# Normalising the attention sums by DMA repacking instead of TensorE transposes

## The chip, the cores and the metric

The kernel runs on one core of one Trainium2 chip. The metric is the device time of one execution in microseconds. Three runs of the kernel before gave 1624.6 us (median; 1623.39 to 1630.55).

## The reference

One transformer layer over x (16 sequences of 512 rows, 256 channels), float32. What is computed, cut to what matters here:

```python
x = x + tanh(g_xattn[0]) * xattn(layernorm(x), ctx)      # 16 heads of 16 channels
# xattn, for each head:
att = where(causal, q @ k.T * scale, -inf);  y = softmax(att) @ v        # self, 512 keys
attc = qc @ kc.T * scale;                    y = y + softmax(attc) @ vc  # cross, 64 keys
return y_of_all_heads @ Wp + bp
x = x + tanh(g_ffn[0]) * ffn(layernorm(x))               # 16 experts, top 2, and a shared one with a convolution
```

Both softmaxes are computed as exponentials times values, with the sum of the exponentials carried as one more value column; each head's result is divided by its own sum, self and cross apart, and the two are added.

## The kernel before

All five engines have one written-out instruction stream each. The attention phase handles one sequence ("batch" b) at a time in a software pipeline: the body of batch b holds the attention of sequence b, the projections of b + 1, and the rest of b - 1 (output projection, residual, second layer norm, router). Bodies are called "pro", "first", "mid" (14 of them), "last" and "post". After the attention phase come the experts and the final combination, some 400 us that the change touches only by reusing memory.

A body has two halves c = 0, 1 (eight heads each, two groups g of four heads). Each half begins with four projection steps i (L1569), between which TensorE also makes the first maxima products of the other half, and then has 24 steps k (L1538). At each step TensorE makes one score tile into one of three "scalar" banks, ScalarE takes its exponential (L869), GpSimd masks it (L700), and "beside" work follows: products whose row maxima VectorE takes (L1199) from one of three "vector" banks. Steps of other work are placed by tables: `PREV_UNITS` (work of b - 1), `CUR_UNITS`, `NEXT_UNITS`, `ROUTE_STEPS` (L65 to L80), keyed by (c, k). Every engine takes its instructions in order, and banks are claimed in order (`claim_v`, L1303: a unit waits until VectorE has drained the one three places earlier).

TensorE multiplies the exponentials by the values (L1412 cross, L1429 self) into two banks of 128 x 512: partition 32j + r is row r (0 to 15 the result, 16 the sum) of head j of the group. ScalarE copies both to `usum` (L835). For every c, g and w ("x" cross, "s" self) TensorE then transposes the 128 x 512 tile in four pieces (`transpose_sums`, L1340), VectorE takes the reciprocal of the sums and multiplies (`normalise`, L1214 and L1216) into y and yc, and GpSimd adds yc to y (`add_cross`, L707). When all 16 heads are there, TensorE transposes y back (`transpose_output`, L1458), VectorE copies it (L1221), and the output projection runs (L1472) at steps 4 to 7 of the next body's first half.

Other lines that matter: ScalarE splits each projection into bf16 parts, the last of them `middle_part(kind, b, c, 3)` after step 1 (L824); VectorE subtracts between them (L1137); GpSimd makes the lowest part (`low_parts`, L712), which lets SP write the parts to memory (L443) and read them back as stack rows, seven DMAs for each of four pairs of heads (L456, L461), each pair when the scores have used the old one. The maxima go through memory too (`max_rows`, L469, L471). ScalarE issues the loads and stores of rows. In "post" TensorE has, beside the rest of the last batch, the products of the shared expert (`shared_units`, L1495) to fill its time.

Of the kernel before, what the change touches and what calls it, by code (L numbers as in the profile page):

```python
# [32 lines left out]
class Events:  # L33
# [23 lines left out]
    def slot(self, kind, name, ring):  # L57
# [10 lines left out]
ROUTE_STEPS = {(0, 5): ("stats", 0), (0, 6): ("stats", 1), (0, 7): ("stats", 2), (0, 8): ("stats", 3), (0, 10): "aggregate", (0, 14): "normalise", (0, 23): "max", (1, 0): "shift", (1, 2): "sum",  # L68
               (1, 3): "invert", (1, 4): "probs", (1, 5): "top", (1, 6): "index", (1, 7): "as float",
               (1, 8): "hot", (1, 9): "both", (1, 10): "weigh", (1, 13): "own rows", (1, 14): "at",  # L70
               (1, 15): "slots", (1, 16): "keep"}
ROUTE_EXP = (1, 1)
# [4 lines left out]
CUR_UNITS = {(1, 6): ("tU", 0, 1, "x"), (1, 11): ("tU", 0, 1, "s"),  # L77
             (0, 2): ("mT", 0, 1), (0, 16): ("mT", 1, 0), (1, 2): ("mT", 1, 1)}
# [4 lines left out]
def attention_phase(nc, x, ctx, g_xattn, W, x1s, g_ffn, router_w, router_bias, turned, rows, keep, ffn, scratch, out):  # L83
# [81 lines left out]
    def vector_units(kind):  # L165
# [4 lines left out]
        if prev:  # L170
            out += [("tU", 1, 1, "x"), ("tU", 1, 1, "s")]
# [4 lines left out]
        if cur:  # L176
            out += [("tU", 0, 0, "x"), ("tU", 0, 0, "s")]
# [4 lines left out]
        if cur:  # L182
            out += [("tU", 1, 0, "x"), ("tU", 1, 0, "s")]
# [10 lines left out]
    def NEXT_START(b):  # L194

        return VU.start("last" if b == B - 1 else "post" if b == B else "mid", b)

# [4 lines left out]
    YADD = Events(lambda kind: ([(1, 1)] if PARTS[kind][0] else []) + ([(0, 0), (0, 1), (1, 0)] if PARTS[kind][1] else []),  # L202
                  LB, credit=4)
# [6 lines left out]
    mscr = nc.dram_tensor("max_scratch", (KC, 2, 3, HU * T), BF16, kind="Internal").ap()  # L210

    with ExitStack() as st:
# [52 lines left out]
        recip = {w: sb(f"recip_{w}", [P, QT, HEAD_GROUP]) for w in ("x", "s")}  # L265
        y = sb("y", [P, QT, H, D])
        yc = [sb(f"yc{g}", [P, QT, HEAD_GROUP, D]) for g in range(2)]
# [42 lines left out]
        norm_step = sem("norm_step")  # L310
# [32 lines left out]
        NFIRST, NW = 8, 14  # L343

        def stack_count(pair, n):
# [14 lines left out]
                      sums=[y[:, :, :, :].rearrange("p t h d -> p t (h d)"),  # L360
# [33 lines left out]
        def _(sp):  # L394
# [78 lines left out]

            load_x(0)
# [10 lines left out]
            sp.dma_start(wp[:, :, :], W["Wp"].rearrange("(k p) c -> p k c", p=P)).then_inc(weights_in, 16)  # L485
# [13 lines left out]
            def body(kind, b):  # L499
                prev, cur, nxt = PARTS[kind]  # L500
                if cur:
                    max_rows(kind, b, 0, 1)
# [33 lines left out]
                if nxt:  # L536
                    write_parts(kind, b, 1)
                if kind == "pro":
                    read_stack(kind, b, 1, 0, width=HEAD_GROUP)
                    max_rows(kind, b, 0, 0)  # L540
                    read_stack(kind, b, 1, 2, width=HEAD_GROUP)
                elif nxt:
                    for pair in range(HU // 2):
                        if pair == 2:
                            max_rows(kind, b, 0, 0)
                        read_stack(kind, b, 1, pair)

# [21 lines left out]
        def _(pool):  # L569
# [93 lines left out]
            def split_max(kind, b, c, g):  # L663

                n = MSPLIT.upto(kind, b, (c, g))
                pool.wait_ge(vector_drained, VU.start(kind, b) - (0 if kind == "first" else 2) if (c, g) == (0, 1) else
# [36 lines left out]
            def add_cross(kind, b, c, g):  # L703
# [1634 lines left out]
```

## Time and profile before

| | |
|---|---|
| median of 3 runs | 1624.6 us |
| the profiled execution | 1628.64 us, span 1626.8 us |
| TensorE busy | 1498.8 us (92%) |
| VectorE busy | 1184.4 us (73%) |
| ScalarE busy | 854.2 us (53%) |
| GpSimd busy | 886.8 us (55%) |
| mean granted TensorE clock | 0.977 |
| DMA | 268.30 MB, mean 165 GB/s |

The busy time of an engine is the time in which one of its instructions runs; TensorE's instructions overlap, and their ends are modelled. A granted clock of 1.00 is 2.4 GHz, 0.50 is 1.2 GHz. In the views PE is TensorE, DVE VectorE, ACT ScalarE, POOL GpSimd, and SPq and ACTq are the DMA issues of SP and ScalarE.

### The profile page before, as it was taken

How to read it: one execution, taken by the hardware profiler on the slowest of the kernel's cores; microseconds unless marked ns; L12 is line 12 of the kernel's file. 1: busy time of each engine (PE TensorE's matmuls, PEld its weight loads, DVE VectorE, ACT ScalarE, POOL GpSimd, SP SyncE). 2: the span in 40 equal slices, each digit the busy share in tenths (PEclk: the TensorE clock that was granted, in tenths of full speed). 3: DMA queues.
4: the chain of work that ended last, by engine and by line, in shares of the span. 5: the costliest groups of instructions: out<-in, count | busy, mean ns of one | idle time of the engine just before them, and what ended most of it. 6: DMA issues, size and time to landing. Idle time of an engine off the chain costs nothing.

```text
span 1626.8 us, 35786 instructions
## 1 busy us (share of the span) xinstructions
PE 1498.8 (92%) x11156; PEld 953.3 (59%) x11219; DVE 1184.4 (73%) x3093; ACT 854.2 (53%) x1823; POOL 886.8 (55%) x1529
## 2 busy tenths in 40 slices
PE   4899999999999999999999999999989988888796
PEld 2456555555655555565556555555447777777564
DVE  5677787877778787877878787788544555554797
ACT  3365665666556666655666665565603322322555
POOL 2244556464655646465565656556544555655663
PEclk8999999999999999999999999999989999999999
DMA  7754544554554454555455454545735664444797
GB/s 169 194 136 123 159 150 139 171 161 139 154 160 142 137 171 137 162 155 157 137 155 167 148 156 145 159 145 161 225 135 161 217 212 145 147 136 132 233 315 251
DMA packets 190614, 268.30 MB, mean 165 GB/s; under 512 B 33049, under 2 KB 136225, under 8 KB 190433
## 3 DMA queue, kind: packets, MB, share of 16 engines
q1 hardware_dynamic: 154208, 196.35, 42.0%
q0 software_dynamic: 12960, 36.51, 6.2%
q10 hardware_dynamic: 23264, 33.19, 6.0%
q8 instruction: 94, 1.54, 0.4%
q14 instruction: 88, 0.71, 0.1%
HBM read 160.28 MB, written 105.66 MB: 163 GB/s over the span
## 4 chain that ended last, share of the span: by engine, by line
PE 71%; DVE 11%; ACT 6%; issue 4%; DMA 3%; POOL 2%; SPq 1%; DVEq 1%; another core or an unknown queue 0%; POOLq 0%; ACTq 0%
PE scalar_bank L1355 10%; PE pv_self L1429 8%; PE vector_bank L1909 8%; PE scalar_bank L1366 7%; PE vector_bank L1403 6%; PE vector_bank L1345 4%; PE vector_bank L1472 4%; PE vector_bank L1314 4%; DVE nmax L1199 3%; PE vector_bank L1400 3%; PE pv_cross L1412 3%; PE vector_bank L1445 2%; PE pv_self L1917 2%; PE scalar_bank L1896 2%; ACT q L808 2%
## 5 line engine op out<-in xcount | busy, mean ns | idle before, releaser
L1199 DVE TENSOR_REDUCE nmax<-vector_bank 128x1 f32<-128x384 f32 (+4 forms) x832 | 512.3, 641 | 87.8 <-PE vector_bank L1403 83.8
L869 ACT ACTIVATE pt<-scalar_bank 128x512 f32<-128x512 f32 x640 | 354.8, 600 | 221.5 <-PE scalar_bank L1366 217.0
L700 POOL TENSOR_SCALAR_AFFINE_SELECT pt<-pt 128x256 f32<-128x256 f32 (+1 forms) x640 | 228.7, 373 | 216.7 <-ACT pt L869 209.4
L1366 PE MATMUL scalar_bank<-stack 99*64 99x512 bf16 (+4 forms) x1280 | 282.3, 320 | 4.4 <-DMA stack<-max_scratch 2.6
L1403 PE MATMUL vector_bank<-stack 96*128 96x128 bf16 (+3 forms) x1024 | 244.0, 302 | 3.4
L1743 POOL DMA_INDIRECT rows<-pt x142 | 138.2, 973 | 124.6 <-DVE pt L1869 76.9
L1355 PE MATMUL scalar_bank<-xnT,w_qk 128*128 128x512 f32 x384 | 185.8, 609 | 1.1 <-ACT xnT L794 1.1
L1400 PE MATMUL vector_bank<-tri,ident_b 128*128 128x128 bf16 (+2 forms) x641 | 151.3, 236 | 14.0 <-DMA stack<-qk_scratch 10.1
L1429 PE MATMUL pv_self<-pt,vst 128*32 128x512 f32 (+3 forms) x2048 | 161.1, 438 | 0.1
L659 POOL DMA_INDIRECT rows<-xn,slot x128 | 131.3, 1026 | 52.9 <-issue 28.1
L1400 PEld LDWEIGHTS vector_bank<-tri,ident_b 128*128 128x128 bf16 x704 | 67.5, 97 | 151.3 <-DVE nmax L1199 79.7
L1909 PE MATMUL vector_bank<-pt 128*128 128x128 f32 x1136 | 150.9, 276 | 0.0
L712 POOL TENSOR_TENSOR parts<-q,parts 128x1600 bf16<-128x1600 f32 x30 | 96.9, 3230 | 94.9 <-ACT parts L824 94.6
L1909 PEld LDWEIGHTS vector_bank<-pt 128*128 128x128 f32 x1136 | 139.0, 193 | 0.1
L1366 PEld LDWEIGHTS scalar_bank<-stack 99*128 99x128 bf16 (+1 forms) x1280 | 102.6, 101 | 62.0 <-ACT pt L869 19.6
L808 ACT ACTIVATE q<-scalar_bank,bias 128x512 f32<-128x512 f32 (+1 forms) x128 | 75.3, 588 | 108.8 <-PE scalar_bank L1355 108.8
L1403 PEld LDWEIGHTS vector_bank<-stack 96*128 96x128 bf16 x1024 | 95.9, 99 | 50.9 <-issue 25.4
L1757 ACT ACTIVATE pt<-scalar_bank 128x256 f32<-128x256 f32 x142 | 54.8, 386 | 113.9 <-PE scalar_bank L1896 97.5
L1429 PEld LDWEIGHTS pv_self<-pt,vst 128*32 128x32 f32 x2048 | 52.4, 109 | 83.0 <-issue 61.4
L1355 PEld LDWEIGHTS scalar_bank<-xnT,w_qk 128*128 128x128 f32 x384 | 69.2, 195 | 52.4 <-issue 50.5
L1862 DVE TENSOR_TENSOR pt<-pt,vector_bank 128x128 f32<-128x128 f32 x142 | 40.2, 283 | 76.5 <-ACT pt L1764 68.1
L1137 DVE TENSOR_TENSOR q<-q,parts 128x512 f32<-128x512 f32 (+1 forms) x128 | 78.4, 613 | 20.7 <-ACT parts L817 16.5
(304 smaller groups left out, 2698.4 us busy)
## 6 DMA issues: line engine op xcount, KB each, us to landing
qk_scratch<-parts SPq DMA_DIRECT2D x31, 1200.0 KB, 4.6
stack<-qk_scratch SPq DMA_DIRECT2D x120, 192.0 KB, 3.0
pt<-rows SPq DMA_DIRECT2D x142, 132.0 KB
stack<-qk_scratch SPq DMA_DIRECT2D x248, 72.0 KB, 2.6
pt<-rows SPq DMA_DIRECT2D x16, 1024.0 KB, 6.0
stack<-qk_scratch SPq DMA_DIRECT2D x124, 128.0 KB, 3.0
stack<-qk_scratch SPq DMA_DIRECT2D x240, 36.0 KB, 2.2
xt<-in_x_dram ACTq DMA_DIRECT2D x15, 512.0 KB, 5.2
```

Source lines behind the costliest of these rows:

```text
L659: pool.indirect_dma_start(out=rows[:, :], out_offset=bass.IndirectOffsetOnAxis(ap=slot[:, i:i + 1], axis=0), in_=src[:, i % QT, :], in_off ...
L700: pool.affine_select(out=v, in_=v, compare_op=ALU.is_ge, fill=0.0, base=0, pattern=pat, channel_multiplier=-1).then_inc(masked, 1)
L808: act.activation(q32[:, cols], bank(kind, ("proj", c, i))[:, 0:cols.stop - cols.start], ACT.Identity, bias=bias[:, 2 * i + c:2 * i + c + 1 ...
L869: act.activation(dst, bank(kind, ("st", c, k))[:, :], ACT.Exp, scale=SCALE).then_inc(scalar_drained, 1)
L1199: dve.tensor_reduce(dst, src, axis=AX, op=ALU.max, negate=True).then_inc(vector_drained, 1)
L1355: last = pe.matmul(ps[:, :], wq[("q", "cq", "k")[i]][:, k, c, :], xnT[:, k, :], start=(k == 0), stop=(k == KC - 1))
L1366: return pe.matmul(out, stack[c][0:rows, head, key0:key0 + nk], stack[c][0:rows, head, q0:q0 + nq], start=True, stop=True, **kw)
L1400: pe.matmul(ps[:, 0:n * w].rearrange("p (h t) -> p h t", t=w)[:, :, qt * P:w], ident_b[:, :], tri[:, 0:n, :], start=True, stop=False, skip ...
L1403: last = pe.matmul(ps[:, i * w:(i + 1) * w], stack[c][0:STACK, h0 + i, qt * P:(qt + 1) * P], stack[c][0:STACK, h0 + i, K0:K0 + w], start=F ...
L1429: last = pe.matmul(pv_self[32 * j:32 * j + 32, kt * P:T], vst[:, kt, c, HEAD_GROUP * g + j, :], src, start=(kt == KT_ORDER[0]), stop=(kt = ...
L1743: pool.indirect_dma_start(out=self.rows[:, :], out_offset=bass.IndirectOffsetOnAxis(ap=self.xg[r][:, self.C:self.C + 1].bitcast(U32), axis=0),
L1909: last = pe.matmul(psGU[q][:, m * P:(m + 1) * P], self.staged[q][:, c, m, :], self.xT[q][:, c, :], start=(c == 0), stop=(c == KC - 1))
```

## The change

The transposes of the sums and of the result, VectorE's normalising and the copies of the result are gone. In their place, for each batch s and half c:

- ScalarE stores both groups' `usum` (cross and self, 128 x 1024 float32, 512 KB each) to a scratch tensor in memory: for c = 0 after its exponentials of steps 0 and 9 of the second half, for c = 1 at the end of the body.
- SP reads the sums alone as 128 x 64 (32 KB), and the results packed: partition 8d + h holds channel d of head h, 2 x 512 elements (512 KB).
- VectorE takes the reciprocal of the 128 x 64 tile: for c = 0 at step 15 of the second half, for c = 1 in the first projection step of the next body.
- SP writes it to memory and reads it back repeated over the 16 channels (512 KB).
- GpSimd multiplies the packed tile (128 x 1024) and adds the cross half to the self half (128 x 512) into `yT`, which the output projection reads: for c = 0 at the end of the body, for c = 1 before the mask of step 4 of the next body (in "post", once it comes there).

The output projection's weights are loaded in the new order of channels. The output projection moves to steps 8 to 11, the router's steps by one to four.

```diff
-PREV_UNITS = {(0, 1): ("yT", 0), (0, 2): ("yT", 1), (0, 4): ("wp", 0), (0, 5): ("wp", 1), (0, 6): ("wp", 2), (0, 7): ("wp", 3),
-              (0, 17): ("rT", 0), (0, 18): ("rT", 1), (0, 19): ("rT", 2), (0, 20): ("rT", 3), (0, 22): ("rl",), (1, 12): ("rk",)}
+PREV_UNITS = {(0, 8): ("wp", 0), (0, 9): ("wp", 1), (0, 10): ("wp", 2), (0, 11): ("wp", 3),
+              (0, 20): ("rT", 0), (0, 21): ("rT", 1), (0, 22): ("rT", 2), (0, 23): ("rT", 3), (1, 0): ("rl",), (1, 14): ("rk",)}
...
+SUMS_INVERTED = (1, 15)
...
-CUR_UNITS = {(1, 6): ("tU", 0, 1, "x"), (1, 11): ("tU", 0, 1, "s"),
-             (0, 2): ("mT", 0, 1), (0, 16): ("mT", 1, 0), (1, 2): ("mT", 1, 1)}
+CUR_UNITS = {(0, 2): ("mT", 0, 1), (0, 16): ("mT", 1, 0), (1, 2): ("mT", 1, 1)}
...
+            def read_sums(s, c):                       # SP
+                n = normalised(s, c)                   # 2 * s + c + 1
+                for g in range(2):
+                    sp.wait_ge(sums_stored[c][g], 16 * (s + 1))
+                if n > 1:
+                    sp.wait_ge(inverse_stored, 16 * (n - 1))
+                rows = uscr[c].rearrange("g (j r) w (k i) -> g j r w k i", r=32, i=SUM_RUN)[:, :, D, :, :, :]
+                sp.dma_start(sums[:, :], rows.rearrange("g j w k i -> (w k) (g j) i")).then_inc(sums_in, 16)
+                if n > 1:
+                    sp.wait_ge(y_added, YADD.credit + n - 1)
+                rows = uscr[c].rearrange("g (j r) w t -> g j r (w t)", r=32)[:, :, 0:D, :]
+                sp.dma_start(packed[:, :, :].rearrange("p w t -> p (w t)"),
+                             rows.rearrange("g j d x -> d (g j) x")).then_inc(packed_in, 16)
...
+            def write_inverse(s, c):                   # SP; waits for VectorE's reciprocal
+            def read_inverse(s, c):                    # SP; waits for the write, reads it repeated
...
             def body(kind, b):                         # SP
+                if prev:
+                    read_sums(b - 1, 1)
+                    write_inverse(b - 1, 1)
+                    read_inverse(b - 1, 1)
                 if cur:
                     max_rows(kind, b, 0, 1)
...
                     write_parts(kind, b, 1)
+                if cur:
+                    read_sums(b, 0)
...
                     for pair in range(HU // 2):
                         if pair == 2:
+                            if cur:
+                                read_inverse(b, 0)
                             max_rows(kind, b, 0, 0)
                         read_stack(kind, b, 1, pair)
+                        if pair == 0 and cur:
+                            write_inverse(b, 0)
...
             def mask_group(kind, b, c, g):             # GpSimd
                 for k, name in enumerate(GROUP):
+                    if k == 4 and (c, g) == (0, 0) and PARTS[kind][0]:
+                        outputs(kind, b, 1)
...
+            def outputs(kind, b, c):
+                n = normalised(b - 1 if c == 1 else b, c)
+                pool.wait_ge(packed_in, 16 * n)
+                pool.wait_ge(inverse_in, 16 * n)
+                pool.tensor_tensor(packed[:, :, :], packed[:, :, :], inverse[:, :, :], ALU.mult).then_inc(scaled, 1)
+                if c == 0 and PARTS[kind][0]:
+                    pool.wait_ge(vector_filled, VU.upto(kind, b, ("wp", QT - 1)))
+                pool.wait_ge(scaled, n)
+                pool.tensor_tensor(yT[:, c, :], packed[:, 0, :], packed[:, 1, :], ALU.add).then_inc(y_added, 1)
...
+            def store_sums(kind, b, c, g):             # ScalarE
+                act.dma_start(uscr[c, g], usum_all[:, 2 * g:2 * g + 2, :]).then_inc(sums_stored[c][g], 16)
...
+            def invert_sums(s, c):                     # VectorE
+                dve.wait_ge(sums_in, 16 * normalised(s, c))
+                dve.reciprocal(sums[:, :], sums[:, :]).then_inc(sums_inverted, 1)
...
                         if nxt:
                             subtract_part(kind, b, c, i)
+                        if prev and (c, i) == (0, 0):
+                            invert_sums(b - 1, 1)
...
             def output_projection(kind, b, t):         # TensorE
                 if t == 0:
-                    pe.wait_ge(vector_drained, VU.upto(kind, b, ("yT", KC - 1)))
+                    pe.wait_ge(y_added, YADD.upto(kind, b, 1))
...
             def shared_units(c, k):                    # "post"
                 if (c, k) == (0, 8):
                     combine.hole_gate(pe, 0)
-                if (c, k) == (0, 23):
+                if (c, k) == (1, 0):
                     combine.hole_up(pe, 0)
```

## Rows read from the trace of the kernel before

**Rows 1.** Table of stretches: stretch, its length, busy us of each engine, clock, DMA.
```profile
620.00:691.00 71.00, 69.07 (x567) 40.63 (x567) 57.03 (x155) 43.88 (x86) 41.39 (x80) 1.00 0.51 154
...
1174.00:1178.00 4.00, 2.94 (x34) 2.12 (x24) 1.86 (x6) 1.47 (x3) 1.46 (x3) 1.00 1.14 311
...
1194.00:1198.00 4.00, 3.39 (x17) 3.35 (x16) 0.49 (x2) 0.00 (x0) 2.08 (x3) 0.50 0.63 233
```

**Rows 2.** Instruction groups of TensorE: count, busy us, mean ns, idle before them.
```profile
L1345 PE MATMUL vector_bank<-ident,usum 128*128 128x128 f32 x512 | 79.5, 283 | 7.0 <-DVE nmax L1199 5.7 <-DVE yc L1216 0.8 <-issue 0.2
...
L1463 PE MATMUL vector_bank<-ident,y 128*128 128x128 f32 x128 | 19.9, 279 | 9.7 <-DVE nmax L1199 8.7 <-POOL y L707 1.0
```

**Rows 3.** ScalarE in order of time: start us, length us, line, instruction.
```profile
606.56 0.60 ACT L869 ACTIVATE pt<-scalar_bank 128x512 f32<-128x512 f32 x1 [1.23 <-PE scalar_bank L1366]
...
622.89 0.60 ACT L835 ACTIVATE usum<-pv_self 128x512 f32<-128x512 f32 x1 [1.71 <-PE pv_self L1429]
...
637.76 0.26 ACT L824 ACTIVATE parts<-q 128x64 bf16<-128x64 f32 x1
...
644.11 2.17 ACT L869 ACTIVATE pt<-scalar_bank 128x512 f32<-128x512 f32 x4 [0.49 <-PE scalar_bank L1366]
...
1175.01 0.60 ACT L835 ACTIVATE usum<-pv_self 128x512 f32<-128x512 f32 x1 [2.18 <-PE pv_self L1429]
```

**Rows 4.** Instruction groups of VectorE.
```profile
L1216 DVE TENSOR_TENSOR yc<-vector_bank,recip_x 128x256 f32<-128x256 f32 x64 | 27.2, 425 | 2.2
...
L1221 DVE COPY yT<-vector_bank 128x512 f32<-128x512 f32 x32 | 20.5, 682 | 1.6 <-PE vector_bank L1463 1.6
L1214 DVE RECIPROCAL recip_s<-vector_bank 128x16 f32<-128x16 f32 x64 | 16.3, 255 | 56.4 <-PE vector_bank L1345 41.3 <-issue 14.8
```

**Rows 5.** Instruction groups of GpSimd.
```profile
L2138 POOL TENSOR_TENSOR stack<-stack,pt 128x1024 f32<-128x1024 f32 x4 | 10.3, 2564 | 21.0 <-ACT pt L2077 20.7
L2112 POOL TENSOR_TENSOR ct<-xn 128x1020 f32<-128x1020 f32 x3 | 5.7, 1889 | 11.5 <-PE vector_bank L2255 11.5
```

**Rows 6.** GpSimd in order of time.
```profile
638.24 3.23 POOL L712 TENSOR_TENSOR parts<-q,parts 128x1600 bf16<-128x1600 f32 x1
641.42 1.62 POOL L700 TENSOR_SCALAR_AFFINE_SELECT pt<-pt 128x128 f32<-128x128 f32 x5
```

**Rows 7.** TensorE in order of time, first half of a middle batch.
```profile
639.24 1.03 PE L1472 MATMUL vector_bank<-w_p,yT 128*128 128x256 f32 x4
640.11 0.38 PE L1366 MATMUL scalar_bank<-stack 99*128 99x384 bf16 x2
...
643.69 0.38 PE L1366 MATMUL scalar_bank<-stack 99*128 99x384 bf16 x2
```

**Rows 8.** VectorE in order of time.
```profile
630.90 1.18 DVE L1137 TENSOR_TENSOR q<-q,parts 128x512 f32<-128x512 f32 x1
```

**Rows 9.** SP's DMA issues in order of time.
```profile
688.22 0.42 SPq L469 DMA_DIRECT2D max_scratch<-mT  x1
...
690.92 1.28 SPq L456 DMA_DIRECT2D stack<-qk_scratch  x3
...
694.19 2.20 SPq L456 DMA_DIRECT2D stack<-qk_scratch  x3
```

**Rows 10.** DMA issues by line: count, KB each, median us to landing.
```profile
stack<-qk_scratch SPq DMA_DIRECT2D x240, 36.0 KB, 2.2
xt<-in_x_dram ACTq DMA_DIRECT2D x15, 512.0 KB, 5.2
...
turned_rows<-xT ACTq DMA_DIRECT2D x15, 512.0 KB, 3.8
```

**Rows 11.** SP's waits: us in total, times, longest us.
```profile
SPq L471 <- DMA max_scratch<-mT: 128.2, 63, 5.6
```

**Rows 12.** TensorE in order of time, the stage after the last batch.
```profile
1180.13 5.27 PE L1472 MATMUL vector_bank<-w_p,yT 128*128 128x256 f32 x16 [0.99 <-issue]
1185.24 5.30 PE L2229 MATMUL pv_self<-xt,parts 128*128 128x512 f32 x12
1192.46 1.62 PE L1440 MATMUL vector_bank<-ident,xn 128*128 128x128 f32 x8 [1.92 <-DVE xn L1040]
```

More of the change, by code:

```diff
@@ L264, in attention_phase @@
         usum = {(w, g): usum_all[:, 2 * g + i, :] for i, w in enumerate(("x", "s")) for g in range(2)}
-        recip = {w: sb(f"recip_{w}", [P, QT, HEAD_GROUP]) for w in ("x", "s")}
-        y = sb("y", [P, QT, H, D])
-        yc = [sb(f"yc{g}", [P, QT, HEAD_GROUP, D]) for g in range(2)]
+        packed = sb("packed", [P, 2, T])
+        inverse = sb("inverse", [P, 2, T])
+        SUM_RUN = 64
+        sums = sb("sums", [P, SUM_RUN])
         yT = sb("yT", [P, KC, T])
@@ L309, in attention_phase @@
         pv_drained = sem("pv_drained")
-        norm_step = sem("norm_step")
+        sums_stored = [[sem(f"sums_stored{c}{g}") for g in range(2)] for c in range(KC)]
+        sums_in, packed_in = sem("sums_in"), sem("packed_in")
+        sums_inverted = sem("sums_inverted")
+        inverse_stored, inverse_in = sem("inverse_stored"), sem("inverse_in")
+        scaled = sem("scaled")
         masked = sem("masked")
@@ L472, in max_rows @@
                              mscr[c, g].rearrange("s (h t) -> s h t", h=HEAD_GROUP)).then_inc(m_in[c][g], 16)
+            def read_sums(s, c):
[12 more added lines that the diff above has]
+            def write_inverse(s, c):
+                n = normalised(s, c)
+                sp.wait_ge(sums_inverted, n)
+                if n > 2:
+                    sp.wait_ge(inverse_in, 16 * (n - 2))
+                sp.dma_start(iscr[c].rearrange("h w (k i) -> (w k) h i", i=SUM_RUN), sums[:, :]).then_inc(inverse_stored, 16)
+            def read_inverse(s, c):
+                n = normalised(s, c)
+                sp.wait_ge(inverse_stored, 16 * n)
+                if n > 1:
+                    sp.wait_ge(scaled, n - 1)
+                rows = iscr[c].rearrange("h w t -> h (w t)").unsqueeze(0).to_broadcast([D, HU, 2 * T])
+                sp.dma_start(inverse[:, :, :].rearrange("p w t -> p (w t)"), rows).then_inc(inverse_in, 16)
             load_x(0)
@@ L537, in body @@
                     write_parts(kind, b, 1)
+                if cur:
+                    read_sums(b, 0)
+                if cur and not nxt:
+                    write_inverse(b, 0)
+                    read_inverse(b, 0)
                 if kind == "pro":
@@ L665, in split_max @@
                 n = MSPLIT.upto(kind, b, (c, g))
-                pool.wait_ge(vector_drained, VU.start(kind, b) - (0 if kind == "first" else 2) if (c, g) == (0, 1) else
+                pool.wait_ge(vector_drained, VU.start(kind, b) if (c, g) == (0, 1) else
                              VU.upto(kind, b, ("sm", c, LAST_SM[g])))
@@ L889, in body @@
                             route_exp(b)
+                        if c == 1 and k == 0:
+                            store_sums(kind, b, 0, 0)
                         if c == 1 and k == 3:
@@ L1338, in transpose_inputs @@
                     last.then_inc(scalar_filled, 1)
-            def transpose_sums(kind, b, c, g, w):
-                ps = claim_v(kind, b, ("tU", c, g, w))
-                pe.wait_ge(pv_drained, PV.upto(kind, b, (w, c, g)) if (c, g) != (1, 1) else PV.start(kind, b) - (w == "x"))
-                for t in range(QT):
-                    last = pe.transpose(ps[:, t * P:(t + 1) * P], usum[w, g][:, t * P:(t + 1) * P], ident[:, :])
-                last.then_inc(vector_filled, 1)
             def projections(kind, b, c, which):
@@ L1543, in main @@
                         shared_units(c, k)
-                if cur:
-                    transpose_sums(kind, b, c, 0, "x")
-                    if c == 1:
-                        pv_cross_products(kind, b, 1, 1)
-                        for kt in KT_ORDER:
-                            pv_self_products(kind, b, 1, 1, kt)
-                    if c == 1 or not nxt:
-                        transpose_sums(kind, b, c, 0, "s")
+                if cur and c == 1:
+                    pv_cross_products(kind, b, 1, 1)
+                    for kt in KT_ORDER:
+                        pv_self_products(kind, b, 1, 1, kt)
             def body(kind, b):
```

112 lines of the change are left out of this document (37 added, 75 removed).

## Prediction, made before the changed kernel ran

> **What bounds the kernel now.** I read four views. First the table of stretches: in a middle batch (71 us) TensorE is busy 69.07 us, VectorE 57.0, ScalarE 43.9, GpSimd 41.4, the DMA engines half the time [rows 1]. TensorE is the bound, and whatever leaves its queue there is worth its own length, if nothing new ends later. Second the instruction groups: the 512 transposes of sums keep TensorE busy 79.5 us and have 7.0 us of idle before them, the 128 transposes of the result 19.9 and 9.7 [rows 2]. Third the order of time around one batch's end, engine by engine, which says when each step is needed. Fourth the DMA issues with their landing times and SP's waits. The reader is to see that every engine has idle time but TensorE, and that SP's chain ahead of a batch's end is long.
>
> I call T the end of the last copy of the sums (ScalarE's L835 at 622.89 ends at 623.5 [rows 3]); a batch is 71.0 us long, so the next T is 694.5.
>
> **What is removed.** TensorE: 40 transposes per batch, (79.5+19.9)/16 = 6.2 us, and with the idle in front of them (16.7/16) 7.2 us. VectorE: multiplications, as many reciprocals (0.25 each) and two copies, 8 x 0.425 + 8 x 0.25 + 20.5/16 = 6.7 us [rows 4]. VectorE isn't the bound, so that is worth nothing by itself. GpSimd loses four short additions.
>
> **What is added, and where it sits.** The second half's sums (c = 1) now go this way: stored by ScalarE (512 KB), read twice by SP (packed, and 32 KB of sums), inverted by VectorE, written by SP, read back repeated, multiplied and added by GpSimd; only then may TensorE begin the output projection, which moved from steps 4 to 7 to steps 8 to 11 of the next batch.
>
> *GpSimd in front of the projection.* GpSimd is in order. Before the product come low_parts (3.23 us, it can begin only when ScalarE's last middle part is done, which now is at 638.02 = T+14.5) and two masks (1.62 us for five, so 0.6) [rows 3, 6]. Three groups of four transposes stand before that middle part in TensorE's queue (0.62 us each by rows 2, less where they overlap; I take 0.47), so it comes at T+13.1. The product of 128x1024 and the sum of 128x512 are not in this trace at this place: 128x1020 took 1.89 and 128x1024 2.56 us [rows 5]. I take 2.3, and half of it, 1.2 (0.9 to 1.3), for the sum, and 0.2 for two hand-overs. The output is ready at T + 13.1 + 3.2 + 0.6 + 2.3 + 1.2 + 0.2 = T+20.6.
> When does TensorE want it? The score of step 8 now ends at 644.07 = T+20.6 [rows 7]. Without the four projections (0.87 apart, 3.5 us), the transposes of the result (19.9/16 = 1.2, and 9.7/16 = 0.6 idle [rows 2]) and 1.4 of sums it could be there at T+13.9; ScalarE's exponentials, four more at 0.54 us after the middle part [rows 3], hold it until about T+15.7. TensorE so waits about 5 us at the first projection and has done the four at T+24.1, where now it is at T+20.6: 3.5 us late. Behind it the other five groups of sums are gone, 5 x 79.5/128 = 3.1 us. So even with every DMA hidden a middle batch comes out 0.4 us longer: the gain is spent as a wait.
>
> *VectorE's inverse in the projection stage.* It stands behind the first subtraction (ends 632.08 [rows 8], T+8.6, then T+7.2) and waits for the sums. SP is the narrow place. Count from the exponential of step 9 in the second half, after which ScalarE stores the last sums of the first half; in the batch before it ends at 607.16 [rows 3], 16.3 us before T, 14.8 with 1.5 us of transposes gone. SP then has: that store's landing 3.8; two reads 0.7; four pairs of stack rows at 3.27 (690.92 to 694.19); the maxima's round trip 2.7 (688.22 to 690.92); writing and reading inverses 0.8 [rows 9, 10]. Sum 21.1, so SP comes to the second half's sums at T+6.3. They land 2.2 later [rows 10], the reciprocal takes 0.3 (16 elements took 0.25; no row has 64, up to the 0.68 of the 512-wide copy [rows 4]): T+8.8. Queued behind it on VectorE are the maxima and subtractions that TensorE's three banks and ScalarE's middle parts wait for. The stall is 1.6 us at least; with a store of 5.2 (as the 512 KB load) and a maxima wait 3 us longer (mean 2.0, longest 5.6 [rows 11]) it is 6.0. I take 2.8. VectorE is nearly full there, so it moves the middle part, low_parts and the output by the same. The inverse written (2.2) and read back repeated (512 KB, 3.8) is there at T+8.8+2.2+3.8 = T+14.8, at the upper bounds T+20; GpSimd asks for it at T+13.1+2.8+3.2+0.6 = T+19.7: I cost the round trip at nothing, under low_parts, and it has 5 us to spare by the one count and none by the other. The first half's inverse (step 15 of the second half) has its sums 6.1 us after step 9 ends, about when VectorE gets there: 0 to 1 us, which the banks cover.
>
> *Clock.* In the stage behind the last batch waits of 1 to 2 us bring the granted clock to 0.50 (1.2 GHz) for a while, where a middle batch has 1.00 [rows 1, 12]. A batch will now hold some 8 us of TensorE idle in one stretch of 20. Between 0 and 3.5 us a batch; I take 1.2.
> The Trainium skill (TensorE: Matmul & The Clock Gate, "Part 1: The HAM clock gate") says that the throttled level is the default and that only sustained activity releases it. By that rule each long wait for the output also costs a stretch at half speed behind it. That the level fell after short waits here agrees; no row shows it for a wait of 5 us.
>
> A middle batch: +0.4 + 2.8 + 1.2 = +4.4 us, 14 of them +62.
>
> *First batch:* only removals, -3. *Last batch of attention:* no projections cover the chain. The output comes at T + 6.3 + 2.2 + 0.3 + 2.2 + 4 + 3.7 = T+18.7 and more, against a start of the projection near T+10 (now after four more products and VectorE's yT copies); the four add 3.5, and TensorE is now at step 8 at T+15: +7, less 3 of removals, plus clock: +6.
>
> *The stage after it* has nothing but the shared expert's products to put under the chain. T is 1175.6 there, the projection starts at 1180.13 [rows 3, 12]. Now: store 3.8, sums 2.2, inverse 0.3, write 2.2, read 3.8, product and sum 3.5, hand-overs 0.5, together 16.3, so at 1191.9: +11.8. The product of L2229 that hid the statistics (1185.24, 5.3 us, between the projection and the transposes at 1192.46) now comes behind the first projection alone and hides nothing: +5.3. The next one comes ahead of the ranks instead of behind them: +5.3 again, TensorE having nothing else there. Together +22; 12 if TensorE fills some of it, 28 if the expert weights, which SP issued just before, hold the small DMAs up (the DMA engines are full from 1174 to 1178, 311 GB/s [rows 1]).
>
> Sum: 62 - 3 + 6 + 22 = +87 on the profiled execution's 1628.6 = 1716; that run lay 4 us above the median of the three shown: 1712.
>
> **Rivals.**
> A, faster: the chain is in time, step 8 finds the output ready. It needs GpSimd 5 us earlier than I count. For it: SP now idles long stretches and TensorE is full. Against: low_parts can't start before ScalarE is done. Then 15 batches at -7.2, and the last stage still +12: 1624.6 - 108 + 12 = 1529; with half of it, 1580.
> B, the GpSimd wait only: SP is early enough, no stall of VectorE, no loss of clock. 14 x 0.4 + 6 - 3 + 22 = +31: 1655. Decided by whether the sums land before T+7.
> C, heavier: the added 4 MB a batch and SP's longer queue also delay the stack rows, or the clock loses its 3.5: +8 a batch, 1624.6 + 112 + 28 = 1765.
> D, cancels: product at the low bound, stage after at 12, stall nothing: within a few us of 1624.6 only if some removed idle comes on top.
>
> **How the numbers follow.** Mine 0.50 (its own range 1685 to 1740), B 0.20, C 0.14, A 0.11, D 0.05. About 0.5% (8 us) is what a measurement of this kernel can tell from no change. Faster 0.11, same 0.05, slower 0.84. Range 1620 to 1765: it holds mine, B and D and leaves out A and C's upper half, 0.18.
>
> **What would show it.** TensorE's projection (L1472 before) idle for 4 to 8 us in front of it in each middle batch, released by GpSimd; VectorE's reciprocal with 2 to 4 us of idle per batch, released by the DMA of sums; middle period near 75 us; granted clock below 0.97; in the stage after, the projection near T+16. Wrong if the period is below 71 us, or if the projection's wait is released by a DMA (then the inverse's round trip, not GpSimd's queue, is the bound), or if the stack rows are what TensorE waits for.

## The result, and the profile after

The changed kernel takes 1906.6 us (median of 10 runs, 1897.1 to 1913.2) against 1624.9 (10 runs, 1620.6 to 1630.6): ratio 1.1725, 95% interval 1.1698 to 1.1752. Slower was predicted, +87 us; it is +282, outside the range.

The page of the changed kernel: busy time by engine, then in 40 slices the granted clock, then three groups of instructions (busy us, mean ns | idle in front of them, what ended it) and two issues of DMAs with their landing time.

```profile
PE 1498.4 (79%) x10516; PEld 924.1 (49%) x10579; DVE 1124.5 (59%) x2837; ACT 853.2 (45%) x1823; POOL 954.0 (50%) x1529
...
PEclk8999898979898898989897989989786899999899
...
L1439 PE MATMUL vector_bank<-tri,ident_b 128*128 128x128 bf16 (+2 forms) x641 | 156.2, 244 | 99.1 <-DVE nmax L1264 88.1
L1502 PE MATMUL vector_bank<-w_p,yT 128*128 128x256 f32 x256 | 95.4, 511 | 145.6 <-POOL yT L763 116.9
...
L758 POOL TENSOR_TENSOR packed<-packed,inverse 128x1024 f32<-128x1024 f32 x32 | 74.8, 2338 | 117.0 <-issue 89.2
...
qk_scratch<-parts SPq DMA_DIRECT2D x31, 1200.0 KB, 4.5
sum_scratch<-usum ACTq DMA_DIRECT2D x64, 512.0 KB, 4.5
```

Two groups of TensorE carry 245 us of idle, where the same two had 15 in the page of before: in front of the output projection (L1502), mostly released by GpSimd's output, and in front of the products that begin a bank of maxima (L1439), mostly released by VectorE's maxima. Those maxima are short operations; VectorE was late with them because it stood for something else. And 640 transposes are gone (99.4 us of TensorE by [rows 2]), yet TensorE is busy 1498.4 us against 1498.8.

One middle batch, the counterpart of [rows 1] (its first row):

```profile
640.50:726.40 85.90, 70.10 (x526) 39.44 (x529) 53.30 (x138) 43.92 (x87) 45.49 (x80) 0.90 0.61 178
```

85.9 us against 71.0, clock 0.90 against 1.00. By the count TensorE has 6.2 us less to do, and it is busy 1.0 longer, so 7.2 us have to be found. Two stretches of the same batch, each behind a wait, have most of them:

```profile
656.00:664.00 8.00, 7.36 (x29) 3.78 (x30) 6.65 (x14) 5.36 (x13) 5.68 (x8) 0.50 0.66 180
670.00:674.00 4.00, 3.39 (x15) 2.48 (x16) 0.85 (x2) 0.60 (x1) 2.23 (x7) 0.50 0.55 152
```

10.75 us of busy time at half the clock are 5.4 us lost, 5.8 with the edges of the stretches; the other 1.4 are not explained. Idle grew from 1.9 to 15.8. (The middle batches are not all alike: 71.0 to 73.1 us before, 84.5 to 90.7 in the changed kernel. Their means are 71.4 and 87.0.)

The same batch in order of time, T (end of the last copy of the sums) being 640.9. SyncE's queue, start and length of each issue:

```profile
639.89 0.54 SPq L505 DMA_DIRECT2D inverse<-inverse_scratch  x1
640.47 0.59 SPq L470 DMA_DIRECT2D max_scratch<-mT  x1
645.20 0.77 SPq L472 DMA_DIRECT2D stack<-max_scratch  x1
646.10 1.27 SPq L457 DMA_DIRECT2D stack<-qk_scratch  x3
647.41 1.83 SPq L462 DMA_DIRECT2D stack<-qk_scratch  x4
649.36 1.46 SPq L457 DMA_DIRECT2D stack<-qk_scratch  x3
650.87 1.82 SPq L462 DMA_DIRECT2D stack<-qk_scratch  x4
653.16 0.56 SPq L483 DMA_DIRECT2D sums<-sum_scratch  x1
...
658.92 0.53 SPq L505 DMA_DIRECT2D inverse<-inverse_scratch  x1
```

ScalarE, VectorE, GpSimd and TensorE:

```profile
640.89 0.33 ACTq L896 DMA_DIRECT2D sum_scratch<-usum  x1
```
```profile
648.00 0.85 DVE L1204 TENSOR_TENSOR q<-q,parts 128x512 f32<-128x512 f32 x1
655.49 0.55 DVE L1272 RECIPROCAL sums<-sums 128x64 f32<-128x64 f32 x1 [6.63 <-DMA sums<-sum_scratch]
```
```profile
644.52 2.34 POOL L758 TENSOR_TENSOR packed<-packed,inverse 128x1024 f32<-128x1024 f32 x1 [6.72 <-issue]
...
663.00 3.22 POOL L768 TENSOR_TENSOR parts<-q,parts 128x1600 bf16<-128x1600 f32 x1
666.16 0.66 POOL L749 TENSOR_SCALAR_AFFINE_SELECT pt<-pt 128x128 f32<-128x128 f32 x2
666.79 2.33 POOL L758 TENSOR_TENSOR packed<-packed,inverse 128x1024 f32<-128x1024 f32 x1
669.30 1.26 POOL L763 TENSOR_TENSOR yT<-packed 128x512 f32<-128x512 f32 x1 [0.18 <-POOL packed L758]
```
```profile
656.64 0.29 PE L1439 MATMUL vector_bank<-tri,ident_b 128*128 128x128 bf16 x1 [5.45 <-DVE nmax L1264]
...
670.61 2.07 PE L1502 MATMUL vector_bank<-w_p,yT 128*128 128x256 f32 x4 [5.99 <-POOL yT L763]
```

The last store is issued at 640.89 and lands some 4.5 us later, at about 645.4. SyncE asks for its sums at 653.16, T+12.3, because the maxima and the third and fourth pair of stack rows are ahead of them. VectorE stands 6.63 us for them (T+14.6), and TensorE, which needs the maxima behind that reciprocal, 5.45. GpSimd had stood 6.72 us at the start: the profile names no releaser ("issue"), but SyncE asks for the first half's repeated inverse at 639.89, and the product of it begins 4.6 us later. GpSimd's scatters and low_parts come late, low_parts at T+22.1, so the output is done at 670.56, T+29.7. The first four projections take 2.07 us where the same four took 1.03 [rows 7]: half the clock, right behind the 5.99 us wait.

The longest single wait is in the stage after the last batch, where T is 1415.0 (a view of SyncE and one of TensorE):

```profile
1424.50 0.52 SPq L483 DMA_DIRECT2D sums<-sum_scratch  x1
```
```profile
1444.74 2.05 PE L1502 MATMUL vector_bank<-w_p,yT 128*128 128x256 f32 x4 [28.75 <-issue]
```

SyncE asks there for the sums of the second half only at T+9.5, behind the weights of an expert and the whole chain of the first half, whose sums it had asked for at 1412.03, themselves behind the weights of two experts. The projection begins at T+29.8.

### The profile page after: what moved, and what is told of

Its sections match the earlier page's. It is cut to its first block and busy times, and to the rows that moved or that the text cites. A ratio compares the mean times of both kernels' runs of the same rounds, so it can differ in the third digit from the quotient of the medians.

```text
span 1903.0 us, 34450 instructions
## 1 busy us (share of the span) xinstructions
PE 1498.4 (79%) x10516; PEld 924.1 (49%) x10579; DVE 1124.5 (59%) x2837; ACT 853.2 (45%) x1823; POOL 954.0 (50%) x1529
## 5 line engine op out<-in xcount | busy, mean ns | idle before, releaser
L930 ACT ACTIVATE pt<-scalar_bank 128x512 f32<-128x512 f32 x640 | 350.8, 601 | 372.8 <-PE scalar_bank L1405 370.6
L1405 PE MATMUL scalar_bank<-stack 99*64 99x512 bf16 (+4 forms) x1280 | 303.8, 348 | 12.6 <-ACT pt L930 6.7
L1442 PE MATMUL vector_bank<-stack 96*128 96x128 bf16 (+3 forms) x1024 | 261.4, 318 | 6.5 <-issue 3.3
L1439 PE MATMUL vector_bank<-tri,ident_b 128*128 128x128 bf16 (+2 forms) x641 | 156.2, 244 | 99.1 <-DVE nmax L1264 88.1
L1502 PE MATMUL vector_bank<-w_p,yT 128*128 128x256 f32 x256 | 95.4, 511 | 145.6 <-POOL yT L763 116.9
L1439 PEld LDWEIGHTS vector_bank<-tri,ident_b 128*128 128x128 bf16 x704 | 71.7, 103 | 245.8 <-DVE nmax L1264 167.4
L1405 PEld LDWEIGHTS scalar_bank<-stack 99*128 99x128 bf16 (+1 forms) x1280 | 107.9, 106 | 91.9 <-issue 28.2
L1502 PEld LDWEIGHTS vector_bank<-w_p,yT 128*128 128x128 f32 x256 | 59.4, 256 | 155.7 <-POOL yT L763 118.7
L1278 DVE TENSOR_TENSOR xr<-vector_bank,xr 128x256 f32<-128x256 f32 x64 | 27.2, 425 | 181.6 <-PE vector_bank L1502 180.3
L758 POOL TENSOR_TENSOR packed<-packed,inverse 128x1024 f32<-128x1024 f32 x32 | 74.8, 2338 | 117.0 <-issue 89.2
```

The source lines that it names most:

```text
L930: act.activation(dst, bank(kind, ("st", c, k))[:, :], ACT.Exp, scale=SCALE).then_inc(scalar_drained, 1)
L1405: return pe.matmul(out, stack[c][0:rows, head, key0:key0 + nk], stack[c][0:rows, head, q0:q0 + nq], start=True, stop=True, **kw)
L1439: pe.matmul(ps[:, 0:n * w].rearrange("p (h t) -> p h t", t=w)[:, :, qt * P:w], ident_b[:, :], tri[:, 0:n, :], start=True, stop=False, skip ...
L1442: last = pe.matmul(ps[:, i * w:(i + 1) * w], stack[c][0:STACK, h0 + i, qt * P:(qt + 1) * P], stack[c][0:STACK, h0 + i, K0:K0 + w], start=F ...
L1502: last = pe.matmul(ps[:, 0:C], yT[:, k, t * P:(t + 1) * P], wp[:, k, :], start=(k == 0), stop=(k == KC - 1))
```

## The experiments

**1. A ladder from nothing to the whole change.** Each rung adds a part; the first four of them leave the attention output out of the result (a constant stands in yT), so their times are lengths only.

The first rung has the new places of the projection and of the router's steps and no chain:

```diff
-                if t == 0:
-                    pe.wait_ge(y_added, YADD.upto(kind, b, 1))
 # read_sums, write_inverse, read_inverse, store_sums, invert_sums, outputs:
+                return
```


> The changed kernel without any of the new chain: no stores, no DMAs of sums, no reciprocal, no GpSimd products; the projection multiplies a constant tile (the normalised attention output is left out). Theory A (TensorE is the bound, so removed products are worth their length): 15 batches at -7 us, the stage after about +8 by its new order: 1624.6 - 105 + 8 = 1528. Rival (VectorE or ScalarE takes over as the bound as soon as the transposes are gone): above 1570. In both the granted clock stays near 0.98.

> The same with all stores and all DMAs of sums, results and inverses, each waiting only for DMAs; no reciprocal, no GpSimd products, the projection still multiplies a constant tile. Theory A: the bytes and SP's queue cost little while nobody waits for them: within 10 us of the kernel with no chain (about 1535). Rival B (SP's longer queue and 64 MB more make the stack rows and maxima late): +4 us a batch or more, 1585 and above, with TensorE idle released by the DMAs of stack rows.

> The same with VectorE's reciprocals in their places, waiting for the sums; no GpSimd products, the projection multiplies a constant tile. Theory A (the changed kernel's trace has 5.3 to 7.5 us of idle before each reciprocal of the projection stage): +4 us of TensorE idle and 2 us of lost clock a batch, so about 90 us above the kernel with DMAs only: 1620. Rival C (the stall is hidden in the slack that VectorE got back): under 20 us, 1555.

> The same with GpSimd's products and sums too, written to a tile that nobody reads, so that only TensorE's wait for them is missing. Theory A: GpSimd is held 6.5 us at a batch's end by the inverse of the first half and works 3.7 us for each product, so low_parts comes some 12 us later than before; without the wait at the projection that shows only through masks and stack rows: +3 us a batch, 1665; the rest to 1906 (240 us, 15 us a batch with its clock) is the wait at the projection. Rival D (GpSimd's lateness costs the same by the masks and the stack rows, and the projection's wait only shows it): near 1880.

Measured (median of 10 runs for the first and last kernel, of 4 for the others), with the ratio to the kernel before, and busy TensorE and clock of each profile:

| kernel | us | ratio, 95% interval | TensorE busy | clock |
|---|---|---|---|---|
| no chain | 1624.8 | 0.999, 0.997 to 1.002 | 1435.0 | 0.977 |
| + stores and reads | 1717.2 | 1.054, 1.049 to 1.059 | 1471.8 | 0.949 |
| + VectorE's reciprocals | 1733.7 | 1.067, 1.061 to 1.071 | 1463.9 | 0.938 |
| + GpSimd's products | 1769.9 | 1.089, 1.083 to 1.094 | 1469.8 | 0.932 |
| + TensorE's wait: the change | 1906.6 | 1.173, 1.170 to 1.175 | 1498.4 | 0.902 |

Without any chain nothing is gained: the removal came out at 0. Then +92, +16, +36, +137. Against the expectations: the first rung was put near 1528, so every later level was too low as well; of the steps, the bare DMAs went the way of rival B and VectorE's reciprocals that of rival C (under 20), GpSimd's products were put at 45, and TensorE's wait at 240, where it is 137. (A rung is what its part costs on top of those below it; in another order the shares would differ.)

The same 10516 products take 63 us more busy time in the changed kernel than in the first rung. The busy column doesn't follow the clock column in between, because part of a low clock falls on idle time. Summed over slices of 1 us, busy time times the missing part of the clock, the loss is 27 us in the first rung, then 66, 70, 75, and 103 in the changed kernel (30 in the kernel before). So the clock costs 76 us more than without a chain, more than the 63; why the rest of TensorE's busy time is 13 us shorter stays open.

Where the bare DMAs cost TensorE its time, in the page of that rung:

```profile
L1400 PE MATMUL scalar_bank<-stack 99*64 99x512 bf16 (+4 forms) x1280 | 294.7, 335 | 98.5 <-DMA stack<-max_scratch 73.8
```

and SyncE's waits in it (us in total, times, longest):

```profile
SPq L472 <- DMA max_scratch<-mT: 171.7, 55, 5.9
...
SPq L481 <- DMA sum_scratch<-usum: 82.9, 14, 7.2
...
SPq L505 <- DMA inverse_scratch<-sums: 53.8, 23, 4.1
```

The maxima rows of the scores reach TensorE late. They are DMAs of SyncE too, and at the start of a batch they stand behind its waits for sums and inverses. Experiment 3 tests that.

**2. The places apart from the chain.**

```diff
-PREV_UNITS = {(0, 8): ("wp", 0), (0, 9): ("wp", 1), (0, 10): ("wp", 2), (0, 11): ("wp", 3),
+PREV_UNITS = {(0, 4): ("wp", 0), (0, 5): ("wp", 1), (0, 6): ("wp", 2), (0, 7): ("wp", 3),
... (the router's steps likewise)
```


> The kernel without the whole chain (no transposes, no stores of the sums, no normalising; a constant stands for the attention output, which is left out of the result), with the projection at steps (0,4) to (0,7) and the router's steps where the kernel before had them. With the new places the same kernel took 1624.8. Theory W (the places cost): the removed transposes and copies are worth some 5 us per batch, as the prediction had it, and the later places of the projection and of the router's steps eat them; then this kernel takes 1540 to 1570. Theory X (the removed work was filler): TensorE's own small waits for maxima, exps and masks take the place of the transposes wherever the projection stands; then it takes 1605 to 1630, and its middle period is 70 to 71.

> The kernel before with its transposes, VectorE normalising and GpSimd sums kept, but the projection at steps (0,8) to (0,11) and the router's steps at the changed kernel's places. Theory W (the places cost): at least 3 us per batch, 1670 to 1700. Theory X: the places alone cost under 1 us per batch in the middle and some 5 to 10 in the stage after the last batch, 1625 to 1645.

1568.4 us (ratio 0.963, 0.962 to 0.965) and 1687.5 (1.036, 1.035 to 1.038). Both agree with theory W: the new places cost 56 us without the transposes (1624.8 - 1568.4, on two chips; 59 by the two ratios) and 59 with them (1687.5 - 1628.6, on one chip), and the removed work is worth 60 us where they aren't moved. The zero of the first rung is these two against each other. The 60 us are less than the 99.4 of the removed transposes: with the old places TensorE is busy 80 us less (1418.8 against 1498.8) and idle 17 us more (144.9 against 128.0). Why the transposes give back only 80, and what the 17 are, stays open. In the kernel before with the new places one wait stands out, in TensorE's waits:

```profile
PE vector_bank L1327 <- issue: 20.1, 15, 1.4
```

It is the transpose of the second half's maxima at step 16, 1.3 us late in each batch. VectorE now adds up the four projections (0.42 us each) and takes their statistics four steps closer to it; that the maxima which it needs come later for this reason is the likely reading, not a tested one. Between that transpose and the one at step 2 lie 15.0 us instead of 13.2; the other three stretches of the batch gave 0.9, 0.7 and 0.3 more, together the 3.7 us of a batch (74.7 against 71.0). Of those three the cause is not shown. (The wait of 20 us in all is there in the first rung too, and in the changed kernel; with the old places it is 6.8.)

**3. SyncE's order in the rung of bare DMAs.**

```diff
+                if cur:
+                    max_rows(kind, b, 0, 1)
                 if prev:
                     read_sums(b - 1, 1)
                     write_inverse(b - 1, 1)
                     read_inverse(b - 1, 1)
-                if cur:
-                    max_rows(kind, b, 0, 1)
```


> The rung with all stores and reads of sums and inverses but no reciprocals, no GpSimd products and no wait of TensorE (1717.2), with one move: SyncE asks for the maxima rows of the first half's second group ahead of its three waits for the second half's sums and inverses, not behind them. The attention output is left out as in that rung. Theory Q (one queue, head of line): the 92 us of that rung are the maxima rows that come late behind SyncE's waits; then this takes 1630 to 1655. Theory R (the transfers themselves, 3 MB more per batch, slow the stack's rows and the exps' inputs): no change, 1705 to 1720.

1680.6 us (1.032, 1.029 to 1.036): 37 of the 92 us are this one position, less than theory Q's 62 to 87 and far from R's none. TensorE's wait for the maxima rows fell from 73.8 to 9.0, and a new one came (L1437, the first maxima products at the start of a batch's second half, 32.3 us in 14 times). I took it for the stack rows behind SyncE's wait for the first half's sums, and moved that read too:

> The rung with all stores and reads but no reciprocals, no GpSimd products and no wait of TensorE (1717.2 as it was; 1680.6 with the maxima rows asked for first), now with both moves in SyncE's order: the maxima rows ahead of the second half's three transfers, and the first half's read of sums behind the first pair of stack rows of the next batch, not in front of all four (its inverses written after the second pair, read after the third). The attention output is left out as in that rung. Theory Q (head of line): SyncE's wait for ScalarE's store of the sums, 5.7 us per batch, holds the stack rows, and TensorE's 32 us of waits at L1437 go with it: 1645 to 1660. Theory R (the transfers as such, 69 MB more): no more to gain, 1675 to 1690.

1704.2 us (1.047, 1.043 to 1.051): 24 worse, not better, and the wait at L1437 grew to 47.0. Both theories are wrong by it, and why the move costs 24 us was not found. That it missed its aim the traces show. These products need the stack rows of the next batch's first half, and their parts are written at the start of a batch, far from the first half's sums. With only the maxima turned (views of GpSimd, SyncE and TensorE):

```profile
652.52 3.22 POOL L758 TENSOR_TENSOR parts<-q,parts 128x1600 bf16<-128x1600 f32 x1 [0.68 <-ACT parts L869]
```
```profile
661.33 0.53 SPq L505 DMA_DIRECT2D inverse<-inverse_scratch  x1
662.04 0.46 SPq L444 DMA_DIRECT2D qk_scratch<-parts  x1
669.87 1.75 SPq L457 DMA_DIRECT2D stack<-qk_scratch  x3
```
```profile
678.95 0.63 PE L1437 MATMUL vector_bank<-stack 96*128 96x128 bf16 x4 [3.37 <-issue]
```

The parts are ready at 655.7, but SyncE writes them at 662.0, behind its requests for the second half's sums and inverses, and the first rows can be read 7.8 us later. Over the middle batches the write stands 3 to 7 us in the queue and 7 to 9 us pass until the read; without a chain it is 0 and 4.6 to 5.6. After the second move it is 2 to 7 and 7 to 9. So a part of the other 55 us of bare DMAs is SyncE's queue, and a part a write that lands more slowly (69 MB more are moved, 337.4 against 268.2). How much each costs was not told apart.

**4. Single repairs of the whole kernel.**

```diff
@@ GpSimd: the first half's outputs behind the next batch's first three scatters
+                    outputs("first" if b == 1 else "last" if b == B else "mid", b - 1, 0)
@@ at the end of the body
-                    outputs(kind, b, 0)
```


> The changed kernel, complete, with one call moved: GpSimd's product and sum of the first half come in the next batch, behind its first three scatters, and not at the end of the batch, where GpSimd waited 6.5 us for the repeated inverse. Theory A (GpSimd's queue in front of low_parts is what makes the output late): low_parts and the output about 6 us earlier, TensorE's idle before the projection from 7.8 to about 2 us, 6 to 8 us a batch with the clock: 1906 - 105 = 1800. Rival E (VectorE's stall at the reciprocal sets the time of low_parts, GpSimd's wait is hidden under it): within 20 us of 1906.

> The changed kernel, complete, with only the second half's reciprocal moved from the projection stage to behind step 1 of the first half. Theory A: VectorE's stall of 6 us goes, but GpSimd's queue still holds low_parts at T+22 to 25, so the output comes no earlier: TensorE arrives at the projection earlier and waits longer; 1 to 3 us a batch by the clock: 1870 to 1890. Rival E: ScalarE's middle part comes 6 us earlier and low_parts with it: 1800.

> Both moves together. If GpSimd's queue and VectorE's stall are two paths to the same step (low_parts), each alone is worth little more than its own overhang and both together more than the sum: low_parts near T+15, output near T+23, TensorE at the projection near T+15.7: 8 us a batch off the changed kernel's 88 plus clock, 1740. Rival (they add): the sum of the two single gains.

GpSimd's move gave 1863.2 (1.149, 1.145 to 1.152), 43 us less; VectorE's reciprocal put behind step 1 of the next batch 1894.4 (1.168, 1.164 to 1.172), 12 less, at the edge of the noise; both 1861.7 (1.147, 1.143 to 1.151), 45 less. All three are short of what was expected (1800, 1870 to 1890, 1740). With GpSimd moved, TensorE's wait at the projection fell from 116.9 to 66.2, and with VectorE moved as well it rose to 151.9 while the 93 us at the maxima went. What VectorE's wait no longer cost, the projection's did, as it would if both hang on the same late sums.

**5. The order of SyncE in the whole kernel.** First GpSimd's repair with both moves of experiment 3 in SyncE's order, and VectorE's reciprocal behind step 3 of the next batch (not step 1).

> The whole changed kernel, nothing left out, with everything that was found to stand in somebody's way moved: GpSimd's outputs of the first half behind the next batch's scatters, VectorE's second reciprocal behind step (0,3), and both moves in SyncE's order. Theory Q (what costs is who stands behind whom in three queues): 1863 less the head-of-line part of the transfers, 37 to 70: 1790 to 1825. Theory L (latency: TensorE waits for the output at the projection, so an earlier maxima row changes nothing, the wait only grows by what is saved elsewhere): 1850 to 1875.

1972.8 us (1.211, 1.208 to 1.214): worse than the change itself, beyond both theories. TensorE's waits in it:

```profile
PE vector_bank L1503 <- POOL yT L764: 226.6, 15, 18.6
PE vector_bank L1440 <- DVE nmax L1267: 41.9, 41, 3.1
```

This order asks for the second half's sums at T+16.3 in the batch looked at, not T+12.3, which makes the output later, and here TensorE waits for it. How much of the 111 us over the version with both repairs belongs to the turned maxima, how much to the move that already cost 24 us in experiment 3, and how much to the later reciprocal was not separated. Then the opposite, with GpSimd's repair alone: the sums are asked for earlier, ahead of the third pair of stack rows, and the packed results are read by a call of their own (`read_packed`).

```diff
...
                                 read_inverse(b, 0)
                             max_rows(kind, b, 0, 0)
+                            if cur:
+                                read_sums(b, 1)
                         read_stack(kind, b, 1, pair)
                         if pair == 0 and cur:
                             write_inverse(b, 0)
+                        if pair == 2 and cur:
+                            write_inverse(b, 1)
+                        if pair == 3 and cur:
+                            read_packed(b, 1)
+                            read_inverse(b, 1)
...
```


> The whole changed kernel with GpSimd's move (1863.2) and one in SyncE's order: the second half's sums are asked for ahead of the third pair of stack rows, their inverses written ahead of the fourth and read repeated behind it, still in the batch before, instead of all at the start of the next body. In the changed kernel SyncE came to them 12.5 us after the batch's end, 7.7 us after they lay in DRAM (the store issued at 640.89 and some 4.5 us of landing, read at 653.16), because it was issuing the third and fourth pair. Theory S (the length of the chain is TensorE's wait): 14 batches times 5 to 7 us less, 1765 to 1795, TensorE's waits for yT nearly gone. Rival G (GpSimd's low parts are next in line, and stack rows come late instead): less than 2 us per batch, 1835 to 1865.

1836.6 us (1.130, 1.124 to 1.137), 27 less than with GpSimd's move alone and 70 less than the change, the best version with the whole change, and within rival G's range: theory S's 1765 to 1795 is missed. Its batch, T = 616.1, in GpSimd's, SyncE's and TensorE's order of time:

```profile
634.04 3.22 POOL L781 TENSOR_TENSOR parts<-q,parts 128x1600 bf16<-128x1600 f32 x1
637.21 0.65 POOL L762 TENSOR_SCALAR_AFFINE_SELECT pt<-pt 128x128 f32<-128x128 f32 x2
639.15 2.34 POOL L771 TENSOR_TENSOR packed<-packed,inverse 128x1024 f32<-128x1024 f32 x1 [1.30 <-issue]
```
```profile
621.10 0.55 SPq L483 DMA_DIRECT2D sums<-sum_scratch  x1
...
626.63 0.56 SPq L500 DMA_DIRECT2D inverse_scratch<-sums  x1
...
631.75 1.27 SPq L509 DMA_DIRECT2D inverse<-inverse_scratch  x1
```
```profile
642.99 2.08 PE L1515 MATMUL vector_bank<-w_p,yT 128*128 128x256 f32 x4 [8.82 <-POOL yT L776]
```

The sums are asked for at T+5.0 instead of T+12.3, and VectorE stands 50 us for sums in the whole run instead of 113: TensorE's wait at the maxima is 15.2, not 93. But TensorE now comes to the projection earlier too, at T+18, and finds two chains that end together: GpSimd's low_parts and masks (T+21.8) and the repeated inverse, asked for at T+15.7 and used at T+23.1. The output is there at T+26.8.

## Why the prediction was too low

**Direction and mechanism held**: TensorE waits in front of the projection for GpSimd, VectorE's reciprocal waits for the DMA of the sums, the clock falls below 0.97. The wait at the projection, 4 to 8 us, was near (5.99 in the batch shown, 7.8 in the mean of 15, at most 11.6); the period, 75 us, was not, nor the projection near T+16 in the last stage (T+29.8). By its own steps:

| step | predicted | measured |
|---|---|---|
| first batch | -3 | -0.8 |
| removed transposes, per batch | -7.2 | -3.8 (60/16) |
| new places of projection and router | nothing for themselves | +56 to 59 in all, 3.7 per batch |
| SyncE at the second half's sums | T+6.3 | T+12.3 |
| VectorE's stall there | 2.8 | 6.6 |
| low_parts begins | T+15.9 | T+22.1 |
| output there | T+23.4 | T+29.7 |
| clock, per batch | 1.2 | 5.8 |
| middle batch | +4.4 | +15.6 |
| last batch | +6 | +21.4 |
| stage after | +22 | +36.9 |

The four lengths, counted from one T to the next, are 219 + 21 + 37 - 1 = 276, the difference of the profiled spans.

The step that failed first is **SyncE's count** to T+6.3. The maxima's round trip was put at 2.7 from one pair of rows [rows 9]; here it took 5.6 (640.47 to 646.10). The four pairs of stack rows, at 3.27 each, were near (3.3, 4.1, 3.1, 3.3). Writing and reading the inverse, booked at 0.8, took 2.5: here the read also waits for the write to land. The rest are the two reads (1.35 for 0.7) and small gaps. The order that asks for these sums at T+5.0 gave 27 us over GpSimd's move alone (experiment 5).

The second is **a part that was not walked through**: the first half's outputs at the end of GpSimd's body. I costed VectorE's side of that chain (0 to 1 us) and not GpSimd's. It waits 6.7 us there for an inverse and does 3.6 us of work in front of the scatters and low_parts: worth 43 us by experiment 4. That the second half's round trip costs nothing under low_parts was right: the second half's product waits for nothing (666.79), low_parts being so late; with the order repaired it becomes a bound (1.30 us).

The third is **the worth of the removal and the moved steps**. The removal was taken at its full length and its idle, 7.2 us a batch, and gave 3.8 where nothing was moved. The moved steps counted only as the place where TensorE waits. Their own cost was no term, and at 56 to 59 us it eats the removal whole.

The fourth is **the clock**, taken at 1.2 from a range of 0 to 3.5. A wait of 6 us is followed by products of double length (2.07 for 1.03), and the 5.45 us wait ahead of it does the same: 5.8 us in the batch shown, 73 us in the whole run over the kernel before. The prediction named the Trainium skill here (TensorE: Matmul & The Clock Gate, "Part 1: The HAM clock gate"): only sustained activity releases the throttled level. This trace agrees, with stretches at 0.50 behind both waits; the term should have been taken from that side.

The last is **the end**. In the last batch the prediction had no stall of VectorE; TensorE stands 10.8 us behind it there, 5.3 at the projection and 4.3 for maxima rows. In the stage after, its chain began with the store at T and held nothing else; SyncE came to the sums at T+9.5, behind expert weights and the first half's chain, and the projection began 13.5 us later than counted.

Rival C named SyncE's longer queue and the clock, at half their size; its late stack rows are seen in the rungs of bare DMAs and are not what TensorE waits for in the changed kernel. Rival B needed the sums before T+7, and they came after T+12.3; rival A fell with experiment 1: even with no wait at all the time is 1624.8.

No kernel here that computes the whole result beats the one before. With a chain that costs nothing at all it would be 1568.4 with the old places, and there the output would have to be ready at step 4, which the kernel before reached at T+15.7 at the latest [rows 7], against T+26.8 in the best repair.

## What to carry to other kernels

A removed operation on the busiest engine is not worth its length without a test: here it gave 60 of 99 us where the rest kept its places, and nothing where it moved. Price the move of each step by itself, by what then stands in front of whose next input. For a chain over several in-order queues, write down for every queue what it does in front of each link, both halves of the loop included, and take waits at their usual length, not at their best. Do so for the last stage too, where other transfers may be ahead in the queue. And the waits of 5 to 6 us that recur on TensorE here cost their length and then the slower clock behind them.

## What was not expected of the hardware

- The clock's bill: 40 transposes fewer per batch and the same TensorE busy time, with a clock of 0.90 over a batch with two waits of 5 to 6 us. Even the rung of bare DMAs, with 0.949, is busy 37 us longer than the one without (1471.8 against 1435.0).
- The write of the parts (1.2 MB) was followed by the first read of them after 4.6 to 5.6 us without a chain, and after 7 to 9 us where SyncE had just asked for the repeated inverse (experiment 3).
- A store of 512 KB from SBUF lands 4.5 us after its issue (3.8 was taken), and the repeated inverse read behind the packed sums served GpSimd 7.4 us after its issue (631.75 to 639.15, low_parts and masks having ended at 637.9).
- The reciprocal of 128x64 took 0.55 us (0.3 was taken), the product of 128x1024 on GpSimd 2.34 (2.3 taken), the sum of 128x512 1.27 (1.2 taken).
